# Token rows of an expert block gathered three blocks ahead instead of two

## The diff under test

The gathers run three blocks ahead instead of two: three are issued before the loop, and in the loop block k+3 is gathered after block k-1 has been scattered. The wait for the scatter of block k-2 ahead of a gather is gone. The number of buffers stays four. `AHEAD` already had the value 3 for the stages that also use it.

```diff
 WSLOTS = 2
 XSLOTS = 4
+AHEAD = XSLOTS - 1
...
-            for k in range(2):
+            for k in range(AHEAD):
                 load_block(k)
             pool.wait_ge(blocks_ready, 1)
             for k in range(BLOCKS):
...
                 if k:
                     send_block(k - 1)
-                if k + 2 < BLOCKS:
-                    if k >= 2:
-
-                        pool.wait_ge(y_sent[k % 2], 16 * (k // 2))
-                    load_block(k + 2)
+                if k + AHEAD < BLOCKS:
+                    load_block(k + AHEAD)
             send_block(BLOCKS - 1)
```

## The program it belongs to

```python
logits = einsum('bsd,de->bse', x, router_w) + router_b      # x = layernorm(h)
top1 = argmax(softmax(logits))
for i in range(8):
    a, g = split(x @ w1[i] + b1[i], 2)                       # 256 -> 2 x 1024
    y = (a * sigmoid(g)) @ w2[i] + b2[i]                     # 1024 -> 256
    out = out + where(top1 == i, y, 0)
return h + out
```

## The kernel as it stood

| | |
|---|---|
| times of three runs | 857.79, 861.19, 865.34 us; median 861.19 |
| profiled execution | 861.2 us, span 859.2 us |
| busy over the span | PE 75%, DVE 66%, ACT 46%, POOL 35% |
| granted clock, whole span | 0.878 |
| 547 to 665 us | PE busy 99.12 of 118 us, granted clock 0.90, DMA share 0.32 |
| 665 to 695 us | PE busy 24.21 of 30 us, granted clock 0.89, DMA share 0.39 |
| 695 to 790 us | PE busy 79.59 of 95 us, granted clock 0.93, DMA share 0.23 |
| 790 to 834 us | PE busy 42.98 of 44 us, granted clock 1.00, DMA share 0.03 |
| 834 to 859 us | PE busy 15.64 of 25 us, granted clock 0.90, DMA share 0.01 |

### Its profile

The page is one execution under the profiler, slowest core; times in us unless marked ns, Lnnn a source line. Parts: engine busy times, 40 slices in busy tenths (PEclk is TensorE's granted clock), DMA queues, the critical chain, the costliest instruction groups (busy, mean ns, idle before and its releaser), DMA issues. The chain is left out here.

```text
span 859.2 us, 15257 instructions
## 1 busy us (share of the span) xinstructions
PE 640.5 (75%) x5888; PEld 524.2 (61%) x5888; DVE 563.6 (66%) x931; ACT 394.0 (46%) x611; POOL 300.4 (35%) x267
## 2 busy tenths in 40 slices
PE   0018859878887996888795675587779779798995
PEld 0014349766666895666674464476668767687884
DVE  7888647777773176888802467685567557587883
ACT  0053305444443361455521236274556556476772
POOL 5401521012324205111133500263536355465663
PEclk9999985598989956999998776698899889899998
DMA  9212752023332103222124931013353332310000
GB/s 243 54 49 104 207 185 73 2 74 92 95 94 81 51 2 111 75 63 71 37 57 122 361 133 66 25 55 138 123 174 114 126 120 70 135 59 29 8 7 0
DMA packets 40454, 79.21 MB, mean 92 GB/s; under 512 B 7755, under 2 KB 27677, under 8 KB 37680
## 3 DMA queue, kind: packets, MB, share of 16 engines
q1 hardware_dynamic: 33024, 61.46, 22.5%
q0 software_dynamic: 5728, 13.65, 5.2%
q10 hardware_dynamic: 1632, 3.15, 1.4%
HBM read 64.23 MB, written 16.74 MB: 94 GB/s over the span
## 5 line engine op out<-in xcount | busy, mean ns | idle before, releaser
L1377 PE MATMUL psum<-w1p,xt 128*128 128x512 f32 x552 | 146.1, 401 | 2.8 <-DVE xt L1706 2.8
L1377 PEld LDWEIGHTS psum<-w1p,xt 128*128 128x128 f32 x552 | 106.5, 193 | 26.2 <-DVE xt L1706 3.6
L1693 DVE TENSOR_TENSOR w1p<-w1s,w1p 128x2048 fp32r<-128x2048 f32 x46 | 106.9, 2327 | 18.7 <-ACT w1p L1478 18.7
L924 DVE TENSOR_REDUCE negm<-ps_attn 128x2 bf16<-128x512 f32 x128 | 83.3, 686 | 39.5 <-PE ps_attn L696 39.1
L641 POOL COPY q<-mrow 8x1024 bf16<-8x1024 bf16 x32 | 33.3, 1040 | 172.4 <-ACT mrow L847 172.4
L1478 ACT ACTIVATE w1p<-w1s 128x2048 fp32r (+1 forms) x46 | 88.2, 1919 | 3.4 <-issue 1.0
L932 DVE TENSOR_TENSOR st<-ps_attn,st 128x512 f32<-128x512 f32 x128 | 81.7, 683 | 5.9 <-PE ps_attn L718 5.7
L1377 PE MATMUL psum<-w2p,ut 128*128 128x256 f32 x552 | 81.9, 302 | 0.8 <-DVE ut L1711 0.8
L694 PE MATMUL ps_attn<-k,q 96*128 96x256 bf16 x256 | 71.0, 305 | 13.6 <-DMA k<-k_scratch 12.5
L853 ACT ACTIVATE st<-st 128x1024 f32<-128x1024 f32 x64 | 67.7, 1060 | 27.3 <-DVE st L932 27.3
L1377 PEld LDWEIGHTS psum<-w2p,ut 128*128 128x128 f32 x552 | 75.8, 208 | 0.9 <-DVE ut L1711 0.9
(11 more groups left out here) (219 smaller groups left out, 1151.1 us busy)
## 6 DMA issues: line engine op xcount, KB each, us to landing
w1s<-in_w SPq DMA_DIRECT2D x8, 2048.0 KB, 9.3
k<-k_scratch SPq DMA_DIRECT2D x192, 64.0 KB, 2.3
w2s<-in_w SPq DMA_DIRECT2D x8, 1024.0 KB, 5.6
rpv<-in_ext_v POOLq DMA_DIRECT2D x32, 128.0 KB, 2.8
rows_scratch<-xh SPq DMA_DIRECT2D x4, 1024.0 KB, 4.4
q_scratch<-parts SPq DMA_DIRECT2D x8, 384.0 KB, 2.9
k_scratch<-parts SPq DMA_DIRECT2D x8, 384.0 KB, 3.8
q<-q_scratch ACTq DMA_DIRECT2D x6, 512.0 KB, 10.6
```

Source lines behind the costliest of these rows:

```text
L924: dve.tensor_reduce(negm[:, n % 2, 2 * pair:2 * pair + 2], ps[:, pair, :].rearrange("p (b k) -> p b k", b=2), AX.X, ALU.max, negate=True). ...
L1377: ins = pe.matmul(out, x[a][c], w[b][c], start=False, stop=(stop and i == 2 and c == n - 1))
L1693: dve.tensor_tensor(w1p[1][:, half, :, :, :], w1s[:, bass.ds(e % WSLOTS, 1), :, :].rearrange("p o c (a h n) -> p (o c) a h n", a=2, h=HALV ...
```

## Expected

TensorE was taken to set the expert stage's pace except where it waits for gathered rows. 22 blocks at 11.0 us instead of 286 us save 44 us, plus 2 us for a short wait: 861 - 46 = 815 us, range 804 to 831.

## Measured

Faster: a run takes 5.9% less time than it did.

| | before | three blocks ahead |
|---|---|---|
| median time | 860.72 us (857.79 to 865.34, 4 runs) | 811.2 us (806.2 to 813.76, 4 runs) |
| ratio, 95% interval | | 0.9413 (0.9347 to 0.9479) |
| profiled execution | 861.2 us, span 859.2 | 813.76 us, span 811.8 |
| first to last block's transposes | 547.4 to 833.3: 285.9 us | 552.0 to 784.3: 232.3 us |
| from there to the end | 25.9 us | 27.5 us |

The loop gave 53.6 us. In the two profiled executions 4.6 us of that were lost ahead of the loop, where both kernels run the same instructions (in the other runs the loop began anywhere from 542.1 to 546.5 us), and 1.6 us behind it, which leaves 859.2 - 811.8 = 47.4 us.

What follows compares the result with a forecast made beforehand.

Steps and rivals of the forecast that it cites:

- The dropped wait is worth nothing: GpSimd's wait for the older scatter ahead of a gather: costs nothing today, as the gather follows the scatter's issue within 0.3 us.
- All waits but the first end, 38 us: TensorE's waits for gathered rows at the transposes, 44.2 us in all, end except the first block's 6.25 us: 38 us.
- Blocks will come every 11.0 us: Expert stage after the change: 22 blocks at 11.0 us, 242 us in place of 286, 44 us less.
- added 2 us: Taken as further gain because the 11.0 us a block still holds a short gather wait.
- 46 us forecast: Whole gain forecast: 44 us from 22 blocks at 11.0 us plus 2 us for a short gather wait.
- The waits meet the weight loads: Expert stage: long waits for rows coincide with weight loads; a gather issued after the 2 MB w1s load came 5.1 us late.
- The slow products after a wait would go too: TensorE's products after each long wait run at the lower clock for some microseconds; that goes too, with no separate size.
- The strongest way to the other side: Weights, not rows, end the wait; TensorE stands at the next copy, time near 858 us; within 1% had chance 0.05.

## Afterwards

### Why the prediction was right, and where its account was wrong

The kernel went from 860.72 to 811.2 us; 815 was forecast, with 804 to 831 as the range.

**Main cause.** Before, the pace of most blocks of the expert stage was not set by TensorE's work but by a ring through GpSimd: transposes of one block, ScalarE's copies, GpSimd's low half of w2p, the scatter's issue, the next gather's issue and landing, and the next transposes. Two blocks ahead, that ring has to close within every block, and in 14 of the 22 blocks TensorE waited for it. It took about 12.05 us for a block with rows even when no large load was under way, and nearly 16 us (654.46 to 670.28) when a 2 MB weight load shared the DMA engines. TensorE needs 10.54. Three blocks ahead, the gather has a second block's time, and from the third on blocks come every 10.54 us; the 22 steps from the first block to the last took 232.3 us instead of 285.9. Four kernels show it as a square: two ahead 862 us, two ahead with both weight loads cut to an eighth 839.3 us, three ahead 811.2 us, three ahead with the loads cut 809.8 us. So about 23 us of the gain (862.0 - 839.3; 16 to 30 us by the interval of that ratio) had been lost to gathers that met a weight load, with the slow products behind the long waits, and the other 28 to 30 us to the ring itself.

**The dropped wait is worth nothing: right.** The change also drops GpSimd's wait for the older scatter. Dropped alone, with the gathers still two ahead, that gave 861.6 us (ratio 1.0009, 0.9971 to 1.0048); with the wait put back, the changed kernel took 806.5 us.

**All waits but the first end, 38 us: right.** TensorE's idle time from the first block's transposes to the last block's fell from 40.7 to 2.7 us, and the one wait for rows left, 6.4 us, stands ahead of the first transposes.

**Blocks will come every 11.0 us: wrong in kind, and the term that was mis-sized.** The prediction took the 11.0 us spacing near the end as TensorE's pace without a weight load, allowed a short wait in it, and added 2 us. That TensorE was busy for 43 of 44 us there made it look like the bound. But the spacing was the ring's, on four empty blocks whose gathers land in 3.1 us; TensorE's own pace was 10.54, so the loop after the change was over-priced by 22 x 0.46 = 10 us; the 2 us taken off for a short wait went the right way and were too few. Against 46 us forecast, the loop gave 53.6. That the total came so close is in part luck: the two profiled executions, 47.4 us apart, lost 6.2 us outside the loop, 4.6 of them where nothing had changed; the medians differ by 49.5 us. With two ahead, a block with rows and no large load took 12 us, not 11; a forecast of 815 to 825 us for cutting the weight loads alone, made from the same 11.0 us, was missed by 14 us.

**The waits meet the weight loads: half of it.** Cutting the 2 MB load alone gave 856.5 us in one run, because the waits moved to the blocks whose gather met the 1 MB load; with both cut, 0.8 to 1.9 us of wait stayed in every block with rows from the fourth on. The Trainium skill, "DMA: Bandwidth & Descriptors", section "Queues, rings and completion order", says that each DMA engine takes turns, packet by packet, between the queues that have work for it; the trace agrees in so far as a gather issued 1.2 us behind a 2 MB load reached TensorE after 7.8 us, and one with no large load beside it after 4.2; the turns themselves no run shows.

**The slow products after a wait would go too: right, and given no price of its own.** The loop's products took 245.2 us of busy time before and 229.6 after, at a granted clock of 0.92 and 0.99. After a wait of 5 us, twelve products ran 2.91 us; with such a wait filled with transposes that nobody uses, 1.68. The Trainium skill, "TensorE: Matmul & The Clock Gate", Part 1, says that the slow clock is the default and that activity lifts it; the trace agrees with these two numbers. Most of these 15.6 us, 12.8, stood in the six blocks behind the long waits, where TensorE was busy throughout at a granted clock of 0.77 to 0.87. It is argued and not shown that they were hardly to be had apart from the ring: the kernel with its waits filled took 883.4 us (ratio 1.0304), and with both loads cut, blocks with rows still took 11.6 to 12.6 us at a granted clock of 1.00.

**The strongest way to the other side, that weights end the wait once rows come early: did not happen.** ScalarE's copies of w1s waited once for a load, 0.4 us, and cutting both loads to an eighth with three ahead changed nothing (809.8 us).

### What to carry to other kernels

When a transfer is asked for one step before its use by an engine that is itself waiting on that step, follow the ring round and add it up: if it is longer than the busiest engine's step, that engine is not the pace, however busy it looks. Here TensorE was busy for 86% of the loop (245.2 of 285.9 us), and yet the chain of work that ended last named GpSimd's instructions and the gather and no product of TensorE. Such a chain only points: the sum of one round (12.05 us against 10.54) is what decides. Before taking the spacing at the end of a loop for its undisturbed pace, look at what those steps carry: empty blocks have shorter transfers.

### What the runs showed of the hardware

- A gather of 128 rows of 2 KB reached its reader 4.2 us after its issue began with no large load under way, and 7.8 us after it beside a 2 MB load, and the gather of an empty block lands in 3.1 us, so most of the 4.2 us does not go with the bytes. GpSimd's own row for the issue (2.0 us) says little of the landing. The Trainium skill, "Perfetto Trace Analysis", section "DMA Instruction — SWDGE (GPSIMD)", states that the end shown there is that of writing the descriptors, not of moving the data; the trace agrees (2.0 against 4.2 us).
- TensorE held a granted clock of 1.00 for 200 us with no idle time: from 584.0 to 784.3 us it was busy for 200.30 of 200.3 us. Waits of up to 1.9 us left the products behind them at full speed (1.67 and 1.68 us for the twelve), those of 5.0 to 5.6 us did not (2.58 to 2.91 us).
- Filling TensorE's long waits kept its clock up and still cost 3% of the time: above all, the next gather then met a w2s load (89.8 us in place of 76.0 for the six blocks behind the filled waits). The phase between GpSimd's gathers and SyncE's loads decides which block pays.
